# A decoder layer pair on one core: the second attention's mask added on VectorE, first keys by sequence, new written order

## The edit

For the 32 units of A1 the mask products go. VectorE reads each head's scores, adds the mask from an f32 table, writes the negated sum to the exponentials' buffer and its minimum (the negated row maximum) in one instruction a head; ScalarE then takes the exponential in place. The scores' bank is free when VectorE has read it. A fourth buffer of exponentials is added. The first four sequences' keys and queries of A0 are projected by sequence and by pair, and the keys laid out by VectorE (0 and 2) and ScalarE (1 and 3); the first transfer of xT0 is split. On GpSimd apply adds a negated mean (a new small VectorE instruction makes it) and the keys' layout has a second multiplication by one. The written lists of all four compute engines are new.

```diff
-MASK_DIAG, MASK_HI, MASK_LO = 64000.0, 15616.0, 9.0
+MASKED, LARGE = 1e9, 3e38
...
+PROBS = 4
+BARE = (A1, RET)
+FIRST = 4
...
 ORDER = {
     "PE": (
-        "projK.0.0 projQ0.0 M.0.0 M.0.1 M.0.2 M.0.3 S.0 projV.0.0 M.1.0 M.1.1 T.0.0 projK.0.1 projQ0.1 M.1.2 T.0.1 "
-        "M.1.3 S.1 projV.1.0 T.0.2 T.0.3 projV.1.1 M.2.0 T.1.0 T.1.1 M.2.1 rT.0 M.2.2 M.2.3 S.2 T.1.2 projK.1.0 "
-        "projK4.0 M.3.0 M.3.1 T.1.3 T.2.0 PV.0 M.3.2 M.3.3 S.3 rT.1 T.2.1 T.2.2 PV.1 M.4.0 T.2.3 y.0 M.4.1 y.1 T.3.0 "
...
+        "firstK.0 firstK.1 firstQ.0 M.0.0 M.0.1 M.0.2 M.0.3 S.0 projV.0.0 projV.0.1 firstK.2 M.1.0 M.1.1 T.0.0 "
+        "projK.0.1 M.1.2 firstQ.1 M.1.3 S.1 projV.1.0 T.0.1 T.0.2 T.0.3 T.1.0 M.2.0 projV.1.1 firstK.3 M.2.1 M.2.2 "
+        "M.2.3 S.2 T.1.1 T.1.2 M.3.0 projK4.0 M.3.1 T.1.3 M.3.2 projQ0 rT.0 M.3.3 S.3 rT.1 T.2.0 PV.0 M.4.0 T.2.1 "
...
-        maskHi = sb("maskHi", [128, B, S], BF16)
-        maskLo = sb("maskLo", [128, B, S], BF16)
+        maskF = sb("maskF", [128, B, S])
...
-        probs = sb("probs", [128, 3, HG * S])
+        probs = sb("probs", [128, PROBS, HG * S])
...
 
         def bd_value(core, b):
 
-            if b >= 2:
-                return core + 1
-            return b + 1 if core == A0 else core + 2
+            return core + 1 if b >= FIRST else core
 
         def stat_no(n, j):
 
...
 
 
             sp.dma_start(w0[:, 0:2, :], t["w0"][:, 0:2, :]).then_inc(first["w0"], 16)
-            sp.dma_start(xT0[:, 0:512], t["xT0"][:, 0:512]).then_inc(first["xT0"], 16)
+            sp.dma_start(xT0[:, 0:256], t["xT0"][:, 0:256]).then_inc(first["xT0a"], 16)
             load("cols", "bfc")
+            sp.dma_start(xT0[:, 256:512], t["xT0"][:, 256:512]).then_inc(first["xT0b"], 16)
             sp.dma_start(xT0[:, 512:], t["xT0"][:, 512:]).then_inc(ld["xT0"], 16)
             sp.dma_start(w0[:, 2:4, :], t["w0"][:, 2:4, :]).then_inc(ld["w0"], 16)
             load("rows", "ident", "X", "ctxT", "w1", "maskI", "gT", "wr", "xpos", "wm", "rbr", "mats",
...
                     pool.wait_ge(ld["cols"], 16)
                 for i in range(HG):
                     last = pool.tensor_scalar(bd[:, 2 * j:2 * j + 2, i, :], pair(src, j).rearrange("p (b s) -> p b s", b=2),
-                                              col("head", i), None, ALU.mult)
+                                              col("head", i), 1.0, ALU.mult, ALU.mult)
                 last.then_inc(bd_ready[j], 1)
 
...
                     m = n if n < 5 else 0
                     pool.wait_ge(rstd_ready, rstd_no(n, j) + 1)
                     for b in (2 * j, 2 * j + 1):
-                        last = pool.tensor_scalar(X[:, b, :], Z[:, b, :], mv[:, m, b, 0:1], rstd[:, m, b:b + 1], ALU.subtract, ALU.mult)
+                        last = pool.tensor_scalar(X[:, b, :], Z[:, b, :], nmean[:, m, b:b + 1], rstd[:, m, b:b + 1], ALU.add, ALU.mult)
                     last.then_inc(x_ready, 1)
                 elif kind == "xb":
...
             def exps(n, i):
                 u = soft_no(n, i)
                 act.wait_ge(negmax, u + 1)
-                if u >= 3:
-                    wait_misc(act, ("T", SOFT[(u - 3) // GROUPS], (u - 3) % GROUPS))
+                bare = QUADS[n][0] in BARE
+                if u >= PROBS and not bare:
+                    wait_misc(act, ("T", SOFT[(u - PROBS) // GROUPS], (u - PROBS) % GROUPS))
                 for h in range(HG):
-                    last = act.activation(probs[:, u % 3, S * h:S * (h + 1)], scores_ps(n, i)[:, S * h:S * (h + 1)], ACT.Exp,
-                                          bias=nmax[:, u % (2 * GROUPS), h:h + 1],
+                    p = probs[:, u % PROBS, S * h:S * (h + 1)]
+                    last = act.activation(p, p if bare else scores_ps(n, i)[:, S * h:S * (h + 1)], ACT.Exp,
+                                          bias=nmax[:, u % (2 * GROUPS), h:h + 1], scale=-1.0 if bare else 1.0,
                                           accum_out=rowsum[:, n % 2, slot_of(i, h):slot_of(i, h) + 1])
                 last.then_inc(probs_ready, 1)
 
...
                     bank = ready(op)
                     act.activation(kT[:, c, 512 * h:512 * (h + 1)], bank, ACT.Identity,
                                    bias=col("bk0" if c == 0 else "bk1")).then_inc(kT_ready[c], 1)
+                elif kind == "firstK":
+                    b, = arg
+                    bank = ready(op)
+                    act.wait_ge(consts, 1)
+                    for i in range(HG):
+                        last = act.activation(bd[:, b, i, :], bank[:, 0:S], ACT.Identity, bias=bkh[:, i:i + 1], scale=col("head", i))
+                    last.then_inc(first_keys[1], 1)
+                elif kind == "firstQ":
+                    j, = arg
+                    bank = ready(op)
+                    act.wait_ge(consts, 1)
+                    act.activation(pair(statT[:, 0, :], j), bank[:, 0:2 * S], ACT.Identity, bias=bqs[:, 0:1],
+                                   scale=SCALE).then_inc(statT_ready[0], 1)
                 elif kind == "projQ0":
-                    h, = arg
                     bank = ready(op)
                     act.wait_ge(consts, 1)
-                    act.activation(statT[:, 0, 512 * h:512 * (h + 1)], bank, ACT.Identity, bias=bqs[:, 0:1],
+                    act.activation(statT[:, 0, S * FIRST:], bank, ACT.Identity, bias=bqs[:, 0:1],
                                    scale=SCALE).then_inc(statT_ready[0], 1)
                 elif kind == "projQ1":
                     j, = arg
...
                 return bank
 
             def row_max(n, i):
+
+                core, b = QUADS[n]
+                u = soft_no(n, i)
                 dve.wait_ge(scores, GROUPS * (n + 1))
-                dve.tensor_reduce(nmax[:, soft_no(n, i) % (2 * GROUPS), :], scores_ps(n, i).rearrange("p (h k) -> p h k", h=HG), AX.X,
-                                  ALU.max, negate=True).then_inc(negmax, 1)
+                if core not in BARE:
+                    dve.tensor_reduce(nmax[:, u % (2 * GROUPS), :], scores_ps(n, i).rearrange("p (h k) -> p h k", h=HG), AX.X,
+                                      ALU.max, negate=True).then_inc(negmax, 1)
+                    return
+                dve.wait_ge(masks, 1)
+                if u >= PROBS:
+                    wait_misc(dve, ("T", SOFT[(u - PROBS) // GROUPS], (u - PROBS) % GROUPS))
+                for h in range(HG):
+                    last = dve.tensor_tensor_reduce(probs[:, u % PROBS, S * h:S * (h + 1)], scores_ps(n, i)[:, S * h:S * (h + 1)],
+                                                    maskF[:, b, :], -1.0, LARGE, ALU.add, ALU.min,
+                                                    nmax[:, u % (2 * GROUPS), h:h + 1])
+                last.then_inc(negmax, 1)
 
             def take_weights(n, i):
...
                     take_weights(*arg)
                 elif kind == "decay":
                     decay(*arg)
-                elif kind == "projK":
-
-                    bank = ready(op)
-                    for b, n in ((0, 1), (1, 1), (2, 2)):
-                        for i in range(HG):
-                            last = dve.tensor_scalar(bd[:, b:b + n, i, :], bank[:, S * b:S * (b + n)].rearrange("p (b s) -> p b s", b=n),
-                                                     col("bk0"), col("head", i), ALU.add, ALU.mult)
-                        last.then_inc(bd_ready[b // 2], 1)
+                elif kind == "firstK":
+                    b, = arg
+                    bank = ready(op)
+                    for i in range(HG):
+                        last = dve.tensor_scalar(bd[:, b, i, :], bank[:, 0:S], col("bk0"), col("head", i), ALU.add, ALU.mult)
+                    last.then_inc(first_keys[0], 1)
                 elif kind == "masks":
                     dve.wait_ge(ld["maskI"], 16)
-                    dve.tensor_scalar(maskHi[:, :, :], maskI[:, :, :], -1.0, MASK_HI, ALU.add, ALU.mult)
-                    dve.tensor_scalar(maskLo[:, :, :], maskI[:, :, :], -1.0, MASK_LO, ALU.add, ALU.mult).then_inc(masks, 1)
+                    dve.tensor_scalar(maskF[:, :, :], maskI[:, :, :], -1.0, MASKED, ALU.add, ALU.mult).then_inc(masks, 1)
                 elif kind == "projV":
                     c, h = arg
...
                     n, j = arg
                     m = n if n < 5 else 0
                     dve.wait_ge(stats_ready, stats_of(n, j))
+                    dve.tensor_scalar(nmean[:, m, 2 * j:2 * j + 2], mv[:, m, 2 * j:2 * j + 2, 0], -1.0, None, ALU.mult)
                     dve.tensor_scalar(vpe[:, m, 2 * j:2 * j + 2], mv[:, m, 2 * j:2 * j + 2, 1], EPS, None, ALU.add).then_inc(mv_ready, 1)
                 elif kind == "route":
...
                 if QUADS[n][0] == RET:
                     pe.wait_ge(wT, u + 1)
                 else:
-                    pe.wait_ge(probs_ready, soft_no(n, i) + 1)
+                    pe.wait_ge(negmax if QUADS[n][0] in BARE else probs_ready, soft_no(n, i) + 1)
 
             def mask(n, i):
 
```

(95 more changed lines are left out.)

## The computation

```python
# L0_attn: causal attention, 16 heads of 8, eight sequences of 128
scores = where(causal, q @ k / sqrt(8), -1e10); prob = softmax(scores); y = (prob @ v) @ Wo.T + bo
x = layernorm(x + y)
# L0_xattn: attention on a context, with an int mask over the keys
logits = q @ k / sqrt(8) + (1.0 - mask) * -1e9
attn = softmax(logits) * group_prob
x = layernorm(x + (attn @ v) @ wo + bo)
x = layernorm(x + experts(x)); x = layernorm(x + memory(x))      # LoRA experts; a filter in frequency
x = layernorm(x + retention(x, ctx)); x = layernorm(x + ffn(x))  # decayed scores without softmax; gated, 512 wide
```

## Baseline

| | us |
|---|---|
| median of 3 runs | 271.83 (271.77 to 272.28) |
| the profiled execution's own time | 272.12 |
| its span in the trace | 270.3 |
| TensorE busy | 248.2 (92%) |
| VectorE busy | 193.5 (72%) |
| ScalarE busy | 161.9 (60%) |
| GpSimd busy | 119.5 (44%) |

### Its profile

One profiled execution on the slowest core, in us unless ns is written; L12 is line 12 of the kernel. 1 busy time (PEld: TensorE's weight loads), 2 busy tenths in 40 slices (PEclk: granted clock), 3 DMA queues, 4 the chain that ended last, 5 costly groups with the idle time before them and its releaser, 6 DMA issues.

```text
span 270.3 us, 6215 instructions
## 1 busy us (share of the span) xinstructions
PE 248.2 (92%) x2061; PEld 178.3 (66%) x2061; DVE 193.5 (72%) x497; ACT 161.9 (60%) x648; POOL 119.5 (44%) x182
## 2 busy tenths in 40 slices
PE   8699989999999999989897878899999999999990
PEld 3345557645675777656574635677689888889880
DVE  1959999998998999999999999937686421101122
ACT  3478889889998768876723351248555637813210
POOL 0128344182338496354839988446247030000306
PEclk9979999999999999999999999999999999999996
DMA  6991000000000006100000000000000000000001
GB/s 161 397 329 34 0 4 4 0 2 1 5 0 2 1 2 242 72 2 1 0 2 4 0 2 1 2 1 2 0 2 0 21 2 0 0 0 2 19 0 40
DMA packets 4237, 9.22 MB, mean 34 GB/s; under 512 B 711, under 2 KB 2542, under 8 KB 4078
## 3 DMA queue, kind: packets, MB, share of 16 engines
q1 hardware_dynamic: 4206, 8.83, 9.4%
HBM read 8.30 MB, written 0.52 MB: 33 GB/s over the span
## 4 chain that ended last, share of the span: by engine, by line
PE 71%; DVE 15%; ACT 5%; issue 5%; POOL 3%; POOLq 0%; DVEq 0%
PE ps L1138 19%; PE ps L952 9%; PE ps L943 7%; PE ps L1130 5%; PE ps L962 5%; ACT probs L569 3%; PE ps L930 3%; PE ps L931 2%; DVE nmax L669 2%; PE ps L996 2%; POOL X L537 2%; PE ps L927 2%; PE ps L1148 2%; DVE weightsT L691 2%; DVE bd L730 2%
## 5 line engine op out<-in xcount | busy, mean ns | idle before, releaser
L569 ACT ACTIVATE probs<-ps,nmax 128x128 f32<-128x128 f32 x256 | 90.0, 387 | 9.3 <-DVE nmax L669 7.8
L569 ACT ACTIVATION_READ_ACCUMULATOR probs<-ps,nmax 128x1 f32 x256 | 58.0, 226 | 0.0
L1138 PE MATMUL ps<-hid,wh 128*128 128x256 f32 x256 | 56.9, 380 | 0.0
L1138 PEld LDWEIGHTS ps<-hid,wh 128*128 128x128 f32 x256 | 48.2, 190 | 7.1 <-issue 0.8
L530 POOL TENSOR_TENSOR rstd<-vpe,mhalf 128x2 f32<-128x2 f32 x24 | 17.1, 714 | 80.0 <-DVE vpe L790 79.8
L669 DVE TENSOR_REDUCE nmax<-ps 128x4 f32<-128x512 f32 x64 | 41.7, 679 | 3.9 <-PE ps L943 3.7
L537 POOL TENSOR_SCALAR X<-Z,mv,rstd 128x128 f32<-128x128 f32 x48 | 38.5, 810 | 2.1
L952 PE MATMUL ps<-ident,probs 128*128 128x128 f32 x256 | 36.4, 276 | 0.7 <-DVE outT L779 0.7
L952 PEld LDWEIGHTS ps<-ident,probs 128*128 128x128 f32 x256 | 29.1, 141 | 8.7 <-issue 2.7
L648 ACT ACTIVATE hid<-ps,cols 128x256 f32<-128x256 f32 x32 | 13.2, 472 | 25.7 <-PE ps L1138 25.6
L943 PE MATMUL ps<-bd,statT 32*128 32x512 f32 x192 | 27.4, 639 | 0.3 <-POOL bd L495 0.2
(11 more groups left out here) (132 smaller groups left out, 395.7 us busy)
## 6 DMA issues: line engine op xcount, KB each, us to landing
wh<-in_wh SPq DMA_DIRECT2D x1, 2048.0 KB, 8.9
rows<-in_rows SPq DMA_DIRECT2D x1, 576.0 KB, 5.6
wh<-in_xT SPq DMA_DIRECT2D x2, 256.0 KB, 3.7
X<-in_X SPq DMA_DIRECT2D x1, 512.0 KB, 6.1
ctxT<-in_ctxT SPq DMA_DIRECT2D x1, 512.0 KB, 6.9
wh<-in_maskI SPq DMA_DIRECT2D x1, 512.0 KB, 7.7
gT<-in_gT SPq DMA_DIRECT2D x1, 512.0 KB, 8.2
wi<-in_wi SPq DMA_DIRECT2D x1, 512.0 KB, 7.0
```

The costliest lines, as they stand in the source:

```text
L569: last = act.activation(probs[:, u % 3, S * h:S * (h + 1)], scores_ps(n, i)[:, S * h:S * (h + 1)], ACT.Exp, bias=nmax[:, u % (2 * GROUPS), ...
L1138: last = pe.matmul(bank[:, 2 * S * half:2 * S * (half + 1)], wh[:, layer - 1, c, o:o + 128], hid[layer - 1][:, j % 2, c, :], start=(c == 0 ...
```

## A guess before measuring

Both TensorE and VectorE were taken as full where the change acts, VectorE the fuller from 100 to 125 us. Terms -1.5 -2.2 +8.5 +1.7 -6 -2 summed to -1.5 us, giving 270.3 us, range 260 to 280.

## Timing with the edit

Run time went up by 2.7%.

The kernel after takes 279.0 us (277.19 to 279.91, 4 runs) against 271.8 us (271.74 to 272.28, 4 runs); the ratio is 1.0268, with a 95% interval of 1.0223 to 1.0312. It is 7.2 us slower. The forecast was 270.3 us, with a range of 260 to 280 us.

The account below looks back on a forecast made before the run.

Parts of the forecast that it names:

- The cost of the masked maximum: Second attention, VectorE: one row maximum becomes four of 128 columns, +0.2 to +0.35 us a unit, +8.5 us in the sum.
- the give-back of 6 us: Freed TensorE and earlier free banks take away perhaps 6 of VectorE's 7.7 us idle between 20 and 170 us.
- The small gains: Earlier start -1.5, first keys on ScalarE -2.2, negated means +1.7, GpSimd apply -2: put at -4.0 us together.
- An earlier start: Start of the kernel: scores start about 1.5 us sooner with the smaller first transfers and products.
- half of the first keys on ScalarE: Start of the kernel: ScalarE takes some 2.2 us of VectorE's 4.45 us of first-keys work.
- the negated means: Apply: 24 small added VectorE instructions, estimated at 0.07 us each, about +1.7 us.
- the faster GpSimd form: Apply on GpSimd: the other form may give 2 us; two took 1.58 us, 2.1% of the chain.
- the chain of waits: Second attention's mask products: two lines, 4.9% of the chain that ended last, 13 us, nearly all on the path.
- The way to a slower kernel: Masked maximum at 0.3 us a head: 32 units cost 19 us, VectorE holds back feed-forward, time about 280 us.

## Afterwards

### Why the prediction was wrong

The main cause: in the attention stretch VectorE, not TensorE, sets the pace, and the change gives VectorE 0.25 us more in each of 32 units. Four masked maxima, at a pitch of 0.21 us each, take 0.85 us where one reduction took 0.60. With the mask left out of the second attention in the old written order the kernel took 271.4 us; with the mask added on VectorE in the same order, and still no mask products, it took 278.7 us (two runs, 277.5 and 280.0). The whole change took 279.0 us against 271.8.

- **The cost of the masked maximum was right.** It was estimated at 0.2 to 0.35 us more a unit, 8.5 us in the sum. The trace gives 0.25 us and 8 us, and VectorE's busy time grew by 8.0 us in all (193.5 to 201.5). In time the pair of runs above gives 7.3 us in the old order, of which VectorE's busy time accounts for 7.0. In the new order a plain maximum without a mask in place of the masked one gave back only 4.3 us (279.0 to 274.7).
- **The step that failed is the give-back of 6 us.** The prediction said that the freed TensorE and the banks that come free earlier would take away some 6 of VectorE's 7.7 idle us. They took away none. VectorE was idle for 7.7 us between 20 and 170 us before, for 7.7 after, and for 7.6 with the mask left out altogether in the old order. Between 50 and 150 us VectorE was busy 94.6 of 100 us before, 94.7 after, and 94.8 with the mask left out altogether, while TensorE fell from 94.6 to 79.9 and 84.8. Without those 6 us the same sum is +4.5 us, or 276.3 us. The trace of the kernel before already spoke against so large a term. The waits that it lists for VectorE from 20 to 170 us come to 4.2 us, 3.6 of them for TensorE:

```profile
DVE nmax L669 <- PE ps L943: 3.0, 8, 0.7
DVE recip L771 <- ACT probs L569: 0.6, 2, 0.4
DVE ptime L823 <- PE ps L1065: 0.3, 1, 0.3
DVE qa L850 <- PE ps L1105: 0.3, 1, 0.3
```

- **The small gains did not arrive either.** An earlier start (-1.5), half of the first keys on ScalarE (-2.2), the negated means (+1.7) and the faster GpSimd form (-2) were put at -4.0 us together. The kernel with the mask's move alone, which has none of them and the old lists, took 278.7 us, and the whole change 279.0, in another set of runs: they and the new lists together gave nothing that can be told from zero. VectorE's own work on the first keys did fall, from 4.5 to 2.7 us.
- **Behind the give-back stands a wrong reading of the chain of waits.** The two mask products made up 4.9% of the chain that ended last, 13 us, and the prediction read nearly all of it as time on the path, though its sum took only the 6 us. Taking them away, with banks free earlier too and nothing put in their place, left the time where it was (271.4 against 271.35 us, ratio 1.0025, interval 0.9987 to 1.0062). Here two engines were both 95% busy, and the chain through TensorE did not tell that VectorE would hold the time just where it was. The prediction had named VectorE as the fuller one from 100 to 125 us, and yet let TensorE's relief pay.
- **The earlier start was real and was lost.** The first maximum came at 8.4 us instead of 10.5, against the 1.5 us forecast. Part of that may be the start of the run, as two other runs with the old first keys had it at 9.5 and 9.7 us. Retention's first decay came 7.5 us later than before, so nothing of the gain is left there.
- **The GpSimd term was at most partly right.** Apply became faster, 0.45 us for 0.81, but in the kernel before these forms alone gave 0.8 us (270.54 against 271.35), an interval that includes nothing, instead of 2. The 24 negated means took 4.2 us of busy records at 175 ns; by the timeline one had a pitch of 0.07 us (74.56 to 74.63), as estimated.
- **The new order is not needed for the loss, but it is not free.** With the mask's move alone in the old order the kernel was already at 278.7 us. With a plain maximum and no mask it took 274.7 us in the new order and 271.4 in the old, although the new order came with faster GpSimd forms and an earlier start. So beside a masked maximum the new lists, first keys and forms cost nothing that is seen, and without it they cost 3.3 us. The two losses don't add, and what each part of the new lists does was not separated.
- **The clock was not the main cause.** After the change TensorE was granted 0.93 from 75 to 100 us and 0.88 from 150 to 170 us, parts of these at the lower level, 1.2 GHz, in place of 2.4. The move of the mask alone, granted 1.00 from 50 to 150 us, took 278.7 us. Of the four runs of the whole change the one with the highest mean clock, 0.991, took 277.2 us, 5.4 us above the kernel before, against 278.3 us for the profiled one at 0.978. As far as these runs tell, one or two of the 7.2 us may lie in the clock, not more. Dummy products that brought the mean clock from 0.978 to 0.990 cost 2.5 us.
- **The way to a slower kernel was right in kind and off in its condition.** It asked for a pitch of 0.3 us a head, and 280 us. The time came out at 279.0 with a pitch of 0.21, because neither the give-back nor the small gains arrived: that the two times lie close is luck. The range of 260 to 280 us held the time, near its end; the direction was wrong.

The Trainium skill, "Perfetto Trace Analysis", section "Identifying the Most-Contended Engine", says to judge VectorE by its occupancy and that TensorE's busy share is not a good measure of how close that engine is to its roofline. The trace agrees: with the mask left out and the lists as before, TensorE's 94.6 of 100 us fell by 9.8 with no change in time, and VectorE's 94.6 stayed, at 94.8.

### What to carry to other kernels

When two engines both look full in a stretch, take the work away from one of them and put nothing in its place: if the time stays, the other one sets the pace there, and moving work onto it costs up to its full length (7.3 of 8 us in the old lists; in the new ones, where VectorE with a plain maximum was busy for only 88.5 of 100 us, 4.3). Price a move by the receiver's pitch times the count, and credit the giver's relief only where the receiver's idle time is seen to wait for the giver. A reduction over one wide tile that must be split into four by head pays for three more instructions, even when each does more work. Lists written for one set of durations and one rule for when buffers come free can lose by themselves when either changes (289.7 us with the mask back on TensorE in the new lists), so test a change of cost in both lists.

### What was not expected of the hardware

- On GpSimd the form of a tensor-scalar instruction counted for more than its size. Apply of 128 x 128 took 810 ns as a subtraction and a multiplication and 464 ns as an addition and a multiplication. The keys' layout of 128 x 256 took 939 ns with one multiplication and 478 ns with a second one by 1.0.
- The masked maximum adds a mask, writes 128 columns and reduces them at a pitch of 0.21 us with its accumulator read, against 0.20 us for a plain element-wise product of 128 columns: the read is nearly hidden.
- TensorE's busy time alone did not tell where its granted clock fell. From 75 to 100 us the engine was busy 19.75 us at a clock of 0.93 in the kernel after, with 173 products, and 19.64 us at 1.00 with the mask's move alone in the old order, with 185.
